# Flat gathers, expert rows turned two tiles ahead, and one selecting matmul for rank offsets, in a two-layer graph network kernel

## The chip, the cores and the metric

The kernel runs on one core of a Trainium2 chip. The metric is the device time of one execution in microseconds (us); the median of several runs is compared. The engines are named PE (TensorE, with PEld for its weight loads), DVE (VectorE), ACT (ScalarE), POOL (GpSimd) and SP (SyncE). Each has its own queue of instructions, and semaphores tie them together.

## What is computed

Two graph layers over 6250 nodes with 256 features, each added to its input and normalized per row. There are 106,250 edges (`src`, `dst`).

The first layer is attention over a hypergraph: an edge's weight is a softmax, over the edges of its source node, of a leaky sum of node and hyperedge projections; weighted rows are summed into hyperedges and from there back into nodes.

```python
xh = (x @ W).reshape(num_nodes, HEADS, OUT_CH)
eh = (hyperedge_attr @ W).reshape(num_edges, HEADS, OUT_CH)
alpha = jax.nn.leaky_relu(jnp.sum(jnp.concatenate([xh[node], eh[edge]], axis=-1) * att, axis=-1), 0.2)
alpha = softmax of alpha over the edges of each node
out_e = segment_sum(Binv[edge] * alpha * xh[node], edge)
out_n = segment_sum(Dinv[node] * alpha * out_e[edge], node)
```

The second is a normalized graph convolution followed by a mixture of 64 experts, two for each row, and a column norm:

```python
m = segment_sum((feats * rsqrt(deg_out))[src], dst) * rsqrt(deg_in)
x = m @ W_gc + b_gc + feats @ W_res + b_res
h1 = gelu(x_rows_of_expert @ w1[e] + b1[e])       # 256 -> 512
h2 = h1 @ w2[e] + b2[e]                           # 512 -> 256
y = x + sum of the two experts' h2, each times its gate
```

## The kernel before

The program is a row of phases, each closed by a barrier of all engines: rank, project, count, softmax, messages_back, first norm, gather, route, dispatch, experts, combine, last norm. Edges are sorted into 49 buckets of 128 nodes, in tiles of 128 edges (928 tiles with the padding); 161 tiles of 128 rows are what the experts work on. There is no scheduler: each engine's queue is written out by hand, with waits on semaphores, and loops (`Fori`) where the body repeats.

**rank** (`phase_rank`, L236 to L322) gives each edge a slot in its bucket, once by source and once by destination. For each of the 49 buckets DVE compares the 832 columns of bucket numbers (`eq`); PE sums them (`column_totals`, L236); after a scan, a second loop over the buckets forms, in two pieces of 512 and 320 columns, the rank inside a column (`upper`, L252) plus the column's offset. The offset is too large for one f16 number and is kept as a low and a high part of 49 rows each, which two matmuls with the selecting matrix `sel` add (L253, L254). DVE then copies the slots where the bucket matches (L307). PE's first matmul waits for all of POOL's constants, `sel` among them (L210, L212).

**messages_back** (`phase_messages_back`) runs over 232 iterations n of Q = 4 tiles, with B = 4 buffers. POOL gathers hyperedge rows by an indirect DMA (L955, into `rowsS`), by indices that DVE casts for each iteration (`idxS`, L1102) together with a one-hot matrix (`ohS`, L1103). PE transposes the one-hot (L983), ACT copies the transposes (L1044) and the nodes' u values of the bucket (`uq`, L1047, each behind a register load), PE gives every edge its u (L995, `pU`). DVE forms the exponents (L1114 to L1118, `lowS`, `zS`), ACT the exponential (L1054), DVE multiplies the gathered rows by the weights (L1123, in place), PE sums them by node (L1008, `pmS`), and DVE adds the sums into the bucket's rows (L1133). DVE's step n is: exponents and multiply of n+1, wait for the sums of n, indices and one-hot of n+4, add of n. PE's step n is: U of n+1, transposes of n+2, sums of n.

**gather** (`phase_gather`) is the same walk for the second layer without attention: DVE casts `idx` (L1320) and forms the one-hot (L1321), POOL gathers rows of `h_table` (L1286), PE sums (L1304), DVE adds (L1337). At its start DVE clears `big2` (L1314), and SP fills `expert_inputs` with zeros (L1274).

**experts** (`phase_experts`) runs over 161 tiles with four buffers of weights and rows. SP loads rows, both weight matrices and a bias row for tile t+4 once the outputs of t are done (L1758 to L1761). PE's step is `hidden(t+1)`, then `outputs(t)`: `hidden` waits for the tile's four loads, transposes the rows (L1783), waits until DVE has copied the transposes (L1842, `xTe`), and runs 8 fp32 matmuls (L1790); ACT applies the gelu (L1827); `outputs` adds the bias as an fp32 matmul of one row (L1799) and runs 4 fp32 matmuls (L1803). DVE copies the result to `ye` (L1848) and POOL stores it (L1863); POOL waits for each store to land before it takes the next.

Of the kernel before, what the change touches and what calls it, by code (L numbers as in the profile page):

```python
# [14 lines left out]
P = 128  # L15
# [109 lines left out]
def phase_rank(nc, k):  # L125

    with ExitStack() as ctx:
        sb = lambda n, s, d: ctx.enter_context(nc.sbuf_tensor(n, s, d))
        ps = lambda n, s, d: ctx.enter_context(nc.psum_tensor(n, s, d))
        sem = k.sem  # L130
        key = sb("key", [P, 2, ECOL], I32)
# [5 lines left out]
        column = sb("one_column", [P, 2 * NTILE - 1], F16)  # L137
        sel = sb("sel", [NTILE, NTILE, P], F16)
        wide1 = sb("wide_ones", [NTILE, ECOL], F32)
        run = sb("run", [NTILE, ECOL], F32)  # L140
        off = sb("off", [NTILE, ECOL], F32)
        offi = sb("offi", [NTILE, ECOL], I32)
        offl = sb("off_low", [NTILE, ECOL], F16)
        offh = sb("off_high", [NTILE, ECOL], F16)
# [4 lines left out]
        base = sb("base", [P, NTILE], F32)  # L149
        basec = sb("base_column", [NTILE, 1], F32)  # L150
# [47 lines left out]
        def _(pool):  # L198
# [10 lines left out]
            pool.memset(column[:, NTILE - 1:NTILE], 1.0).then_inc(s_const, 1)  # L209
            o(pool.memset(sel[:, :, :], 0.0))  # L210

            pool.affine_select(out=sel[:, :, :], in_=sel[:, :, :], compare_op=ALU.not_equal, fill=1.0,  # L212
                               base=0, pattern=[[-1, NTILE], [0, P]], channel_multiplier=1).then_inc(s_const, 1)
# [15 lines left out]
        def _(pe):  # L229
            pe.wait_ge(s_const, 8)  # L230
            pe.wait_ge(s_u16, 1)
            for j in range(2):
                for b in range(NTILE):
                    pe.wait_ge(s_eq, j * NTILE + b + 1)
                    for c, w in halves:
                        last = pe.matmul(T[0:NTILE, c:c + w], column[:, NTILE - 1 - b:2 * NTILE - 1 - b], eq[b][:, c:c + w],  # L236
                                         start=(b == 0), stop=(b == NTILE - 1))
# [5 lines left out]
                pe.matmul(pB[0:NTILE, 1, 0:1], base[0:1, :], k.ones[0:1, 0:1], start=True, stop=True).then_inc(s_bcol, 1)  # L243
                pe.wait_ge(s_off, j + 1)
                for b in range(NTILE):
# [4 lines left out]
                    for c, w in halves:  # L250
                        v = V[:, n % 2, c:c + w]
                        pe.matmul(v, upper16[:, :], eq[b][:, c:c + w], start=True, stop=False)  # L252
                        pe.matmul(v, sel[:, b, :], offl[:, c:c + w], start=False, stop=False)  # L253
                        last = pe.matmul(v, sel[:, b, :], offh[:, c:c + w], start=False, stop=True)  # L254
# [3 lines left out]
        def _(dve):  # L258
            o = k.order.on(dve)
            dve.memset(key[:, :, :], NTILE * P).then_inc(s_kset, 1)  # L260
            dve.wait_ge(s_keys, 64)
            for j in range(2):
# [14 lines left out]
                o(dve.tensor_tensor_scan(run[:, :], wide1[:, :], T[0:NTILE, 0:ECOL], 0.0, ALU.mult, ALU.add))  # L277
                o(dve.tensor_scalar(diag[:, :], k.ident[0:NTILE, 0:NTILE], run[:, ECOL - 1:ECOL], None, ALU.mult))
# [9 lines left out]
                o(dve.tensor_tensor(base[:, :], ends[:, :], tiles[:, :], ALU.subtract))  # L288
                o(dve.tensor_scalar(base[:, :], base[:, :], float(P), -MIDDLE, ALU.mult, ALU.add))
                dve.sem_inc(s_base, 1)  # L290
                dve.wait_ge(s_bcol, j + 1)
                o(dve.tensor_copy(basec[:, :], pB[0:NTILE, 1, 0:1]))

                o(dve.scalar_tensor_tensor(off[:, :], run[:, :], basec[:, :], T[0:NTILE, 0:ECOL], ALU.add, ALU.subtract))
                o(dve.tensor_copy(offi[:, :], off[:, :]))
                o(dve.tensor_scalar(offi[:, :], offi[:, :], 2047, None, ALU.bitwise_and))
                o(dve.tensor_copy(offl[:, :], offi[:, :]))
                o(dve.tensor_tensor(offh[:, :], off[:, :], offl[:, :], ALU.subtract))
# [583 lines left out]
def phase_messages_back(nc, k):  # L882
# [3 lines left out]
    with ExitStack() as ctx:  # L886
# [11 lines left out]
        idx = sb("idxS", [P, B, Q], I32)  # L898
# [47 lines left out]
        def _(pool):  # L946
            bound = pool.to_reg(HCH * P - 1)
            pool.wait_ge(s_tb, 16)
            with pool.Fori(0, NI // B) as i:
                for u in range(B):  # L950

                    pool.wait_ge(s_idx, i * B + u + 1)
                    pool.sem_inc(idle["pool"], 1)
                    for q in range(Q):
                        pool.indirect_dma_start(rows[:, u, q, :], None, k.OEB[:, :],  # L955
                                                bass.IndirectOffsetOnAxis(ap=idx[:, u, q:q + 1], axis=0),
                                                bounds_check=bound).then_inc(s_g[u], 16)
# [72 lines left out]
        def _(act):  # L1030
# [8 lines left out]
            def copy(n, u):  # L1039
                act.wait_ge(s_T, n + 1)  # L1040

                act.wait_ge(s_U, n + 1)
                act.sem_inc(idle["act"], 1)
                act.activation(ohT[:, u % 2, :, :], pO[:, u % 2, :, :], ACT.Copy).then_inc(s_Tc, 1)  # L1044
                for q in range(Q // 2):
                    b = act.value_load(tab[0:1, bass.ds(n * (Q // 2) + q, 1)], min_val=0, max_val=NTILE - 1)
                    act.activation(uq[:, u % 2, q, :, :].rearrange("p s n -> p (s n)"),  # L1047
                                   u3[:, bass.ds(b, 1), :, :].rearrange("p a s n -> p (a s n)"), ACT.Copy).then_inc(s_uq, 1)
# [7 lines left out]
            copy(0, 0)  # L1056
            copy(1, 1)
            exp(0, 0)

            def step(n, u, left):  # L1060
                if left > 1:
# [10 lines left out]
        def _(dve):  # L1072
# [11 lines left out]
            dve.memset(k.big1[:, :, :], 0.0).then_inc(s_z, 1)  # L1084
            dve.wait_ge(s_bc, 1)
# [10 lines left out]
            dve.wait_ge(s_in, loaded)  # L1096
            dve.wait_ge(s_z, 1)

            def prepare(n, u):
                cols = bass.ds(n * Q, Q)  # L1100

# [1066 lines left out]
```

## Time and profile before

| | us |
|---|---|
| median of 3 runs | 8396.32 (8386.88 to 8404.07) |
| profiled execution | 8391.59 |
| its span | 8390.0 |
| messages_back, first to last gather | 1547 |
| gather phase, first to last gather | 1394 |
| rank, first slot loop | 123 |
| experts | some 900 |

The profile is one execution. Its windows view gives each engine's busy time in a stretch, with the number of instructions, the mean granted clock of TensorE (1.00 is 2.4 GHz, 0.50 is 1.2 GHz), the busy share of the DMA engines and what they moved. The view by line groups instructions and says for how long their engine sat idle before them and what ended that. The timeline shows single instructions, with the same in brackets.

### The profile page before, as it was taken

What the parts mean: (1) busy time and instruction counts of PE and PEld (TensorE: products, weight loads), DVE (VectorE), ACT (ScalarE), POOL (GpSimd) and SP (SyncE); (2) the same over time, 40 slices, a digit from 0 to 9 for tenths busy, and PEclk for the clock granted to TensorE, in tenths of its full rate; (3) what the DMA queues carried; (4) which work ended last, traced back from release to release, by engine and by line L of the source; (5) the groups of instructions that cost most, each with busy time, mean ns of one, the idle gap of its engine ahead of it and who ended that gap; (6) DMA issues with size and microseconds to landing.
All of it is one profiled execution on the core that took longest, in us unless ns stands there. A gap on an engine that the chain in (4) does not pass through costs nothing. (4 is left out here: it accounts for less than half of the span.)

```text
span 8390.0 us, 96348 instructions
## 1 busy us (share of the span) xinstructions
PE 4019.6 (48%) x19182; PEld 2473.9 (29%) x19183; DVE 4038.4 (48%) x7542; ACT 2003.0 (24%) x3720; POOL 4434.4 (53%) x4044
## 2 busy tenths in 40 slices
PE   7611110566643333355555552455555570888820
PEld 2110100233310000044444442233333350666620
DVE  5200000899989999945555557322222242111127
ACT  0000000122269999711111111000000021222201
POOL 0277777577745555466666662566666504000042
PEclk6555555899976666667777766666666685999965
DMA  0000000011110000044444444533333501777731
GB/s 9 9 9 8 9 8 1 34 38 39 37 62 28 28 28 28 26 84 82 81 80 81 80 82 71 202 87 87 89 86 87 78 0 65 238 234 235 234 111 44
DMA packets 363033, 612.40 MB, mean 73 GB/s; under 512 B 101060, under 2 KB 233095, under 8 KB 362984
## 3 DMA queue, kind: packets, MB, share of 16 engines
q0 software_dynamic: 159408, 295.77, 16.6%
q1 hardware_dynamic: 196376, 284.10, 10.8%
q10 hardware_dynamic: 7200, 32.03, 1.0%
q8 instruction: 13, 0.21, 0.0%
q14 instruction: 36, 0.29, 0.0%
HBM read 506.74 MB, written 104.90 MB: 73 GB/s over the span
## 5 line engine op out<-in xcount | busy, mean ns | idle before, releaser
L955 POOL DMA_INDIRECT rowsS<-hyperedge_rows,idxS x928 | 996.5, 1074 | 605.2 <-issue 309.3
L108 POOL DMA_INDIRECT slots_by_target<-pay,target_slot x831 | 962.8, 1159 | 662.8 <-PE OE L877 429.1
L1286 POOL DMA_INDIRECT rows<-h_table,idx x928 | 964.1, 1039 | 589.0 <-DVE idx L1320 330.3
L108 POOL DMA_INDIRECT slots_by_source<-pay,source_slot x831 | 882.1, 1061 | 579.3 <-issue 579.3
L1304 PE MATMUL pm<-rows,ohT 128*128 128x257 f32 x1856 | 727.5, 552 | 830.0 <-issue 351.9
L1304 PEld LDWEIGHTS pm<-rows,ohT 128*128 128x128 f32 x1856 | 477.0, 275 | 1080.1 <-issue 997.3
L877 PE MATMUL OE<-Pb,xs 128*32 128x512 f32 (+1 forms) x2352 | 411.4, 864 | 738.8 <-DVE xs L741 504.6
L582 PE MATMUL running<-onehot_edge,onehot_node 128*128 128x512 bf16 (+1 forms) x2784 | 599.7, 363 | 276.3 <-SPq L519 97.8
L1008 PE MATMUL pmS<-rowsS,ohS 128*128 128x256 f32 x1856 | 646.3, 511 | 9.7 <-DVE rowsS L1123 9.5
L722 DVE SCALAR_TENSOR_TENSOR Pb<-negative_b,ai,low 128x1251 f32<-128x1251 f32 x392 | 588.2, 1523 | 15.6 <-ACT low L808 15.6
L1337 DVE TENSOR_TENSOR big<-big,pm 128x257 f32 x464 | 196.4, 423 | 803.1 <-issue 598.2
L729 DVE CUSTOM_DVE_ANT_0 Pb<-Pb,log_counts_in 128x1251 f32<-128x1251 f32 x392 | 562.8, 1456 | 0.0
L562 DVE TENSOR_SCALAR onehot_node<-iota,edges 128x128 bf16<-128x128 f16 x928 | 527.1, 568 | 18.4 <-PEq L586 11.5
L1863 POOL DMA_DIRECT2D expert_outputs<-ye x161 | 87.4, 543 | 837.3 <-issue 427.5
L814 ACT ACTIVATE Pb<-Pb,ntop 128x1251 f32<-128x1251 f32 x392 | 523.7, 1336 | 11.1 <-DVE ntop L729 5.2
L808 ACT ACTIVATE low<-negative_b,ai 128x1251 f32<-128x1251 f32 x392 | 516.7, 1331 | 15.8 <-DVE Pb L722 5.1
L563 DVE TENSOR_SCALAR onehot_edge<-iota,edges 128x1251 bf16<-128x1251 f16 x928 | 518.4, 559 | 2.4 <-issue 2.4
L1008 PEld LDWEIGHTS pmS<-rowsS,ohS 128*128 128x128 f32 x1856 | 481.5, 272 | 97.4 <-issue 10.7
L433 PE MATMUL pX<-W,xT 128*128 128x256 f32 x236 | 120.7, 667 | 786.5 <-issue 785.0
L582 PEld LDWEIGHTS running<-onehot_edge,onehot_node 128*128 128x128 bf16 x2784 | 262.7, 102 | 613.6 <-issue 451.4
L1848 DVE COPY ye<-pY 128x256 f32<-128x256 f32 x161 | 68.4, 425 | 766.3 <-PE pY L1803 766.3
L995 PE MATMUL pU<-uq,ohTS 128*128 128x16 bf16 x2784 | 106.6, 172 | 669.1 <-ACT uq L1047 548.1
(298 smaller groups left out, 6492.1 us busy)
## 6 DMA issues: line engine op xcount, KB each, us to landing
w<-in_L_gnn_w_dram SPq DMA_DIRECT2D x322, 512.0 KB
negative_log_counts<-log_counts ACTq DMA_DIRECT2D x49, 625.5 KB
log_counts_in<-negative_log_counts SPq DMA_DIRECT2D x49, 625.5 KB
expert_inputs<-zeroE SPq DMA_DIRECT2D x23, 896.0 KB
xt<-expert_inputs SPq DMA_DIRECT2D x161, 128.0 KB
expert_outputs<-ye POOLq DMA_DIRECT2D x161, 128.0 KB, 4.4
rowsS<-hyperedge_rows,idxS POOLq DMA_INDIRECT x928
rows<-h_table,idx POOLq DMA_INDIRECT x928
```

The source lines that it names most:

```text
L108: self.pool.indirect_dma_start(self.table[:, :], bass.IndirectOffsetOnAxis(ap=self.slot[:, c:c + 1], axis=0), self.pay[:, c, :], None, bou ...
L562: dve.tensor_scalar(ohn[:, u, q, :], k.iota16[:, 0:P], e[:, 0:1], None, ALU.is_equal).then_inc(s_oh, 1)
L563: dve.tensor_scalar(ohe[:, u, q, :], k.iota16[:, :], e[:, 1:2], None, ALU.is_equal).then_inc(s_oh, 1)
L582: last = pe.matmul(run[:, c:c + w], ohn[:, u, q, :], ohe[:, u, q, c:c + w], start=False, stop=True, skip_group_check=True)
L722: dve.scalar_tensor_tensor(Pb[:, h, :], nb[:, h, :], ai[:, u, h:h + 1], low[:, h % HALF, :], ALU.subtract, ALU.min).then_inc(s_x, 1)
L729: dve.tensor_tensor_reduce(Pb[:, h, :], Pb[:, h, :], lc[:, u, :], 1.0, CEIL, ALU.add, ALU.min, ntop[:, u, h:h + 1]).then_inc(s_m, 1)
L808: act.activation(low[:, h % HALF, :], nb[:, h, :], ACT.Identity, bias=ai[:, u, HEADS + h:HEADS + h + 1], scale=0.2).then_inc(s_low, 1)
L814: act.activation(Pb[:, h, :], Pb[:, h, :], ACT.Exp, bias=ntop[:, u, h:h + 1], scale=-1.0, accum_out=asum[:, u, h:h + 1]).then_inc(s_e, 1)
L955: pool.indirect_dma_start(rows[:, u, q, :], None, k.OEB[:, :], bass.IndirectOffsetOnAxis(ap=idx[:, u, q:q + 1], axis=0), bounds_check=boun ...
L1008: last = pe.matmul(pm[:, (u % 2) * (Q // 2) + g, 0:FEAT], oh[:, u % B, q, :], rows[:, u % B, q, 0:FEAT], start=(q % 2 == 0), stop=(q % 2 = ...
L1286: pool.indirect_dma_start(rows[:, u, q, 0:FEAT], None, k.H[:, :], bass.IndirectOffsetOnAxis(ap=idx[:, u, q:q + 1], axis=0), bounds_check=b ...
L1304: last = pe.matmul(pm[:, (u % 2) * (Q // 2) + g, 0:FEAT + 1], oh[:, u, q, :], rows[:, u, q, :], start=(q % 2 == 0), stop=(q % 2 == 1))
```

## The change

There are four parts. In rank, the low and high parts of the offsets are stacked in one tensor of 113 rows (low in rows 0 to 48, high in rows 64 to 112), so that one matmul with a selecting matrix of two diagonals adds both. In messages_back and the gather phase, all indices are cast at once, POOL's loop becomes flat code that waits for PE's sums of the iteration four before, and the steps of DVE and ACT are put in another order. In experts, the rows have a semaphore of their own, PE transposes those of t+2 ahead of the hidden layer of t+1, and the bias is split into three bf16 parts whose sum is the fp32 value, stored to memory once, loaded per tile and added by one bf16 matmul of three rows.

```diff
@@ phase_rank
-        sel = sb("sel", [NTILE, NTILE, P], F16)
+        sel = sb("sel", [ROWS, NTILE, P], F16)
...
             pool.affine_select(out=sel[:, :, :], in_=sel[:, :, :], compare_op=ALU.not_equal, fill=1.0,
-                               base=0, pattern=[[-1, NTILE], [0, P]], channel_multiplier=1).then_inc(s_const, 1)
+                               base=-HIGH, pattern=[[-1, NTILE], [0, P]], channel_multiplier=1).then_inc(s_const, 1)
...
                         pe.matmul(v, upper16[:, :], eq[b][:, c:c + w], start=True, stop=False)
-                        pe.matmul(v, sel[:, b, :], offl[:, c:c + w], start=False, stop=False)
-                        last = pe.matmul(v, sel[:, b, :], offh[:, c:c + w], start=False, stop=True)
+                        last = pe.matmul(v, sel[:, b, :], offp[:, c:c + w], start=False, stop=True)
@@ phase_messages_back
-            with pool.Fori(0, NI // B) as i:
-                for u in range(B):
-
-                    pool.wait_ge(s_idx, i * B + u + 1)
...
+            pool.wait_ge(s_idx, 1)
+            for n in range(NI):
+                if n >= B:
+
+                    pool.wait_ge(s_mm, (n - B) * (Q // 2) + Q // 2)
+                for q in range(Q):
...
             def step(n, u, left):
+                if left > 2:
+                    buckets(n + 2, u + 2)
                 if left > 1:
                     exp(n + 1, u + 1)
                 if left > 2:
...
+            dve.wait_ge(s_in, loaded)
+            dve.tensor_scalar(idx[:, :], edges[:, :, 1], 0.0, None, ALU.max).then_inc(s_idx, 1)
             dve.wait_ge(s_bc, 1)
...
-            def step(n, u, left, gathered):
-                if left > 1:
+            def step(n, u, gathered, more):
+
+                at = buckets(n - 1)
+                dve.wait_ge(s_mm, n * (Q // 2))
+                dve.sem_inc(idle["dve"], 1)
+                prepare(n + B - 1, u + B - 1)
+                if more:
                     exponents(n + 1, u + 1, gathered)
+                add(n - 1, u - 1, at)
+                if more:
                     weigh(n + 1, u + 1)
-                if left == B:
-
-                    dve.wait_ge(s_mm, n * (Q // 2) + Q // 2)
-                    dve.sem_inc(idle["dve"], 1)
-                    prepare(n + B, u)
-                add(n, u)
@@ phase_gather
+            dve.wait_ge(s_in, loaded)
+            dve.tensor_copy(idx[:, :], edges[:, :, 1]).then_inc(s_idx, 1)
             dve.memset(k.big2[:, :, :], 0.0).then_inc(s_m0, 1)
...
@@ phase_experts
+            sp.dma_start(b2r[:, :], k.b2[:, :]).then_inc(s_in, 16)
             sp.wait_ge(s_in, loaded)
+            sp.wait_ge(s_b2, 1)
+            sp.dma_start(k.b2parts[:, :, :], b2p[:, :, :]).then_inc(s_b2s, 16)
+            sp.wait_ge(s_b2s, 16)
...
-                sp.dma_start(xt[:, u, :], k.xbuf[bass.ds(t * P, P), :]).then_inc(s_ld[u], 16)
+                sp.dma_start(xt[:, u, :], k.xbuf[bass.ds(t * P, P), :]).then_inc(s_lx[u], 16)
...
-                pe.matmul(pY[:, u, 0:FEAT], k.ones[0:1, :], b2[:, w, :], start=True, stop=False)
                 pe.wait_ge(s_g, t + 3)
                 pe.sem_inc(idle["pe"], 1)
+                pe.matmul(pY[:, u, 0:FEAT], ones3[:, :], b2[:, w, :], start=True, stop=False)
...
+            def step(t, u, i, turning, hiding):
+                if turning:
+                    turn(t + 2, (u + 2) % B, i * 16 + (32 if u + 2 >= B else 16))
+                if hiding:
+                    hidden(t + 1, (u + 1) % B, i * 48 + (96 if u + 1 >= B else 48))
+                outputs(t, u)
```

The new `turn` holds the two transposes with their waits (for the rows, and for DVE's copy two tiles before), which `hidden` loses. In the gather phase POOL's code changes as in messages_back, and DVE's `add` waits once for both sums of an iteration.

POOL in messages_back, with what each row waits for (`source_idx_ready` is DVE's cast, `messages_summed` are PE's sums). Before:

```order
L949 UNCONDITIONAL_BRANCH [waits hyperedge_rows_stored]
L949 ISA
L955 DMA rowsS<-hyperedge_rows,idxS 128x264 [waits source_idx_ready]
L955 DMA rowsS<-hyperedge_rows,idxS 128x264 x3
L952 REGISTER_ALU
L955 DMA rowsS<-hyperedge_rows,idxS 128x264 [waits source_idx_ready]
```

After:

```order
L960 DMA rowsS<-hyperedge_rows,idxS 128x264 [waits source_idx_ready,hyperedge_rows_stored]
L960 DMA rowsS<-hyperedge_rows,idxS 128x264 x15
L960 DMA rowsS<-hyperedge_rows,idxS 128x264 [waits messages_summed]
L960 DMA rowsS<-hyperedge_rows,idxS 128x264 x3
L960 DMA rowsS<-hyperedge_rows,idxS 128x264 [waits messages_summed]
```

The first 16 gathers now stand behind one wait, and each later group of four behind PE's sums in place of DVE's cast.

DVE in one step of the loop of messages_back, from the exponents on (`edge_exps_ready` is ACT's exponential). Before:

```order
L1118 TENSOR_SCALAR zS<-zS 128x32 [waits dve_order]
L1122 REGISTER_ALU
L1123 TENSOR_TENSOR rowsS<-rowsS,wS 128x4x256 [waits edge_exps_ready]
L1145 ISA
L1102 ISA [waits messages_summed]
L1102 TENSOR_SCALAR idxS<-edgesS 128x4
L1103 ISA
L1103 TENSOR_TENSOR ohS<-iota,edgesS 128x512
L1127 ISA
L1127 TENSOR_LOAD tabrowS
```

After, from the start of a step:

```order
L1155 ISA
L1114 ISA [waits messages_summed]
L1114 TENSOR_TENSOR ohS<-iota,edgesS 128x512
L1121 REGISTER_ALU
L1122 ISA [waits edge_u_summed]
L1125 SCALAR_TENSOR_TENSOR lowS<-rowsS,pU 128x32 [waits hyperedge_rows_gathered2]
L59 ISA
L1126 TENSOR_TENSOR zS<-rowsS,pU 128x32 [waits dve_order]
```

The wait for the sums moved from behind the multiply to the head of the step; the two adds and then the multiply follow the exponents.

PE in experts, the tiles ahead of the loop and the first step of it. Before:

```order
L1783 MATMUL pTe<-ident,xt 128x128 x2
L1790 MATMUL pH<-xTe,w 128x128 x8
L1808 UNCONDITIONAL_BRANCH
L1808 ISA
L1780 ISA
L1783 MATMUL pTe<-ident,xt 128x128 x2
L1785 REGISTER_ALU
L1790 MATMUL pH<-xTe,w 128x128 x8
```

After:

```order
L1816 MATMUL pTe<-ident,xt 128x128 x4
L1828 MATMUL pH<-xTe,w 128x128 x8
L1854 UNCONDITIONAL_BRANCH
L1854 ISA
L1813 ISA
L1816 MATMUL pTe<-ident,xt 128x128 x2
L1822 ISA
L1823 REGISTER_ALU
L1824 REGISTER_ALU
L1828 MATMUL pH<-xTe,w 128x128 x8
```

Two tiles (four transposes) are turned before the first hidden layer, so the pair in a step belongs to the tile after the one whose hidden layer follows it.

## Rows read from the trace of the kernel before

**Rows 1.** Windows of five stretches: start and end, length, busy time of each engine.

```profile
core 0: us, PE busy (x) PEld busy (x) DVE busy (x) ACT busy (x) POOL busy (x), PEclk, DMA share, GB/s
47.00:170.00 123.00, 123.00 (x291) 22.57 (x291) 53.29 (x49) 0.00 (x0) 0.00 (x0) 0.50 0.00 0
...
3577.00:5124.00 1547.00, 873.77 (x5506) 681.89 (x5504) 808.79 (x2064) 291.32 (x917) 996.53 (x928) 0.73 0.47 81
5283.00:6677.00 1394.00, 719.53 (x1838) 472.21 (x1839) 383.63 (x922) 0.00 (x0) 963.96 (x928) 0.64 0.37 98
...
7133.00:7140.00 7.00, 4.72 (x20) 4.11 (x21) 0.85 (x2) 0.70 (x1) 0.00 (x0) 0.56 1.07 368
...
7300.00:7600.00 300.00, 256.74 (x1505) 207.79 (x1504) 42.04 (x108) 77.29 (x226) 29.20 (x54) 1.00 0.75 234
```

**Rows 2.** Timeline of PE in the slot loop: start, duration, engine, line, operation.

```profile
82.98 0.61 PE L253 MATMUL slots_by_bucket<-off_low,sel 49*128 49x512 f16 x1
...
83.38 0.63 PE L254 MATMUL slots_by_bucket<-off_high,sel 49*128 49x512 f16 x1
...
84.33 0.45 PE L253 MATMUL slots_by_bucket<-off_low,sel 49*128 49x320 f16 x1
...
84.57 0.47 PE L254 MATMUL slots_by_bucket<-off_high,sel 49*128 49x320 f16 x1
```

**Rows 3.** Timeline of POOL at the start of rank.

```profile
9.50 5.93 POOL L212 TENSOR_SCALAR_AFFINE_SELECT sel<-sel 49x6272 f16<-49x6272 f16 x1
```

**Rows 4.** Timeline at the start of messages_back: gathers 1, 8, 17, one multiply.

```profile
3577.03 1.07 POOL L955 DMA_INDIRECT rowsS<-hyperedge_rows,idxS  x1 [54.75 <-issue]
...
3585.99 1.23 DVE L1123 TENSOR_TENSOR rowsS<-rowsS,wS 128x1024 f32<-128x1024 f32 x1 [0.38 <-ACT wS L1054]
3586.34 1.77 POOL L955 DMA_INDIRECT rowsS<-hyperedge_rows,idxS  x1 [0.30 <-issue]
...
3600.21 1.01 POOL L955 DMA_INDIRECT rowsS<-hyperedge_rows,idxS  x1 [0.30 <-issue]
```

**Rows 5.** POOL by line in 3600:5100 and 5300:6670: busy, mean, idle before, releasers.

```profile
L955 POOL DMA_INDIRECT rowsS<-hyperedge_rows,idxS x897 | 962.3, 1073 | 537.8 <-DVE idxS L1102 291.8 <-issue 246.0
...
L1286 POOL DMA_INDIRECT rows<-h_table,idx x912 | 947.6, 1039 | 421.3 <-issue 254.7 <-DVE idx L1320 166.6
```

**Rows 6.** Timeline of one restart of POOL in messages_back.

```profile
4382.35 0.17 DVE L1102 TENSOR_SCALAR idxS<-edgesS 128x4 int32 x1 [2.11 <-remote]
...
4382.47 0.47 PE L995 MATMUL pU<-uq,ohTS 128*128 128x16 bf16 x12 [2.35 <-ACT uq L1047]
...
4383.31 1.01 POOL L955 DMA_INDIRECT rowsS<-hyperedge_rows,idxS  x1 [2.18 <-DVE idxS L1102]
```

**Rows 7.** Timeline of DVE at the start of the gather phase.

```profile
5271.73 10.55 DVE L1314 MEMSET big<- 128x12593 f32 x1 [2.57 <-issue]
```

**Rows 8.** Experts, 7160:8000: the copy to `ye` by line, the store's own view.

```profile
L1848 DVE COPY ye<-pY 128x256 f32<-128x256 f32 x150 | 63.7, 425 | 716.4 <-PE pY L1803 716.4
...
  POOL expert_outputs L1863: 753.8, 149
...
DMA to landing us min/median/max: 2.4/4.5/5.9
```

**Rows 9.** Timeline of PE in one tile of experts.

```profile
7604.01 2.02 PE L1790 MATMUL pH<-xTe,w 128*128 128x128 f32 x16 [0.72 <-DVE xTe L1842]
...
7605.96 0.69 PE L1799 MATMUL pY<-b,ones 1*128 1x256 f32 x2
...
7606.58 1.99 PE L1803 MATMUL pY<-w,hT 128*128 128x256 f32 x8
...
7608.41 0.38 PE L1783 MATMUL pTe<-ident,xt 128*128 128x128 f32 x2
...
7609.76 2.02 PE L1790 MATMUL pH<-xTe,w 128*128 128x128 f32 x16 [0.96 <-DVE xTe L1842]
```

**Rows 10.** A late U in messages_back (timeline); project's matmuls by line (page).

```profile
4300.52 0.19 DVE L1114 SCALAR_TENSOR_TENSOR lowS<-rowsS,pU 128x32 f32<-128x32 f32 x1 [6.99 <-remote]
...
L433 PE MATMUL pX<-W,xT 128*128 128x256 f32 x236 | 120.7, 667 | 786.5 <-issue 785.0
```

## What the change was predicted to do

> **What bounds the kernel now.** I read the stages by windows first, since the phases run one after another behind barriers and each has another limit; then, inside a stage, the groups by line (which engine idles, and on whom), and last the timeline of one step. The sum is made against the profiled execution, 8391.6 us (span 8390.0); the median shown is 8396.3, 4.7 us above it, which is less than the runs shown differ among themselves. A difference of 0.2% (17 us) is about what can be told from none.
>
> Four stages are touched [rows 1]. In **rank**, the loop that makes slots keeps PE busy for 123.00 of 123.00 us while DVE is busy 53.29 of them: PE is the limit, at a granted clock of 0.50, the 1.2 GHz level. In **messages_back** 928 gathers take 1547 us, in 232 iterations of four: 6.67 us per iteration. In the **gather** phase 928 take 1394 us, 6.01 per iteration. There POOL is busy only 64% and 69%; what it waits for decides. In **experts** PE is busy 256.74 of 300 us at full clock with the DMA engines at 0.75: PE and the waits inside its chain.
>
> **Rank.** One 832-column pass per bucket goes. Of the six matmuls per bucket the low ones start 0.40 us (512 columns) and 0.24 us (320) before the next [rows 2], so 0.64 us x 98 buckets = 63 us. What binds then is still PE: 123 us hold 49 buckets' worth of copies, 2.51 us per bucket, and 1.87 stay above the DVE copy of 53.29/49 = 1.09. Added on POOL, ahead of the constants that PE waits for before its first matmul, is a second pass over `sel`; the present one takes 5.93 us [rows 3]. I count it whole, with 1 us for the small copies, since PE's first matmul waits for POOL; it could be hidden only if DVE's comparisons were later. -63 + 7 = **-56** (bounds -50 to -63).
>
> Here the rows and a rule stand apart. The Trainium skill (TensorE: Matmul & The Clock Gate, What's actually happening) says that the slow clock is the default and that matmul activity releases it; the row of a PE with no idle time at 0.50 does not agree. If the loop did go to 2.4 GHz, DVE's copy would bind at 1.09 and the loop would lose 98 x (2.51 - 1.09) = 139 us in place of 63; that is a rival below.
>
> **messages_back.** Unhindered, POOL issues a gather per 1.32 us: 1.01 of work and 0.30 of issue. A gather that starts inside DVE's multiply of `rowsS` (1.23 us) is stretched to 1.77; so the first 16 back-to-back gathers take 23.18 us, 1.45 each, 5.80 per iteration [rows 4]. Since the multiply stays, 5.80 is the floor I count with; 4 x 1.32 = 5.28 is the outer bound. Of the idle time in the steady part, 291.8 us is put down to DVE's `idxS`, before 135 gathers, against 246.0 of plain issue [rows 5].
> What makes POOL wait is a chain. DVE casts indices for n+4 only after it has finished the exponents and the multiply of n+1 and then seen the sums of n. While it works through this POOL has two iterations to issue. The change casts all indices once, so POOL waits for the sums of n itself and has three, 5.8 us more of cover. One restart shows the rest [rows 6]: the cast starts at 4382.35, the next gather at 4383.31. Also the U matmuls (4382.47) wait 2.35 us for ACT's second `uq` copy; with those copies ahead of the exponential, and the register loads ahead of the waits, they no longer follow the transposes. DVE's new first wait, for the sums of n-1, holds all of DVE's queue, on which ACT's exponential and PE's sums wait in turn; that is one step later than the sums it needs anyway, so I cost it at nothing as long as PE finishes sums within a step; if it does not, the cost is the slower rival.
> With most stalls gone I take 5.86 per iteration (5.80 and a few stalls): 232 x (6.67 - 5.86) = 188 us less, 1 us for the cast of 928 columns at the start (the memset below takes 10.55 us for 12,593 columns): **-187**. Bounds: if stalls stay and each restart loses only the hop over DVE, some 0.45 us of that 0.96 (between DVE's own 0.17 and the whole), 135 x 0.45 = 61; at 5.28 it is -322, with nothing to support it but single gathers, so the end I take is -270, most of the 291.8 us of idle time.
>
> **Gather phase.** The cast is moved ahead of the 10.55 us memset [rows 7], so the first gather can start some 9 us sooner; I take 8, since the zero fill fills the DMA engines then. Afterwards 166.6 us are idle on `idx` against 254.7 of issue [rows 5]. The old order here already left three iterations of cover, so only the hop goes: about 110 restarts x 0.45 = 50. **-58** (bounds -30 to -165, the second with all the 166.6 us gone).
>
> **Experts.** 150 tiles in 840 us are 5.60 us per tile [rows 8]. In one tile [rows 9] the hidden layer runs 7604.01 to 7605.96 (1.95), the bias to 7606.58 (0.62), the outputs to the next transposes at 7608.41 (1.83), and from those to the next hidden layer at 7609.76 pass 1.35, of which 0.96 is the wait for DVE's copy `xTe` (0.72 a tile earlier). Transposing two tiles ahead leaves the transposes' own 0.38. The bias as one bf16 matmul with 3 rows in place of two fp32 passes takes between 0 and 0.31 (half); I take 0.15. Sum 1.95 + 0.15 + 1.83 + 0.38 = 4.31; I take 4.40 for what DMA costs. Loads must then move 234 GB/s x 5.60 / 4.40 = 298 GB/s; the first loads moved 368 with nothing else going on [rows 1]. `xt` for t+4 is now needed about a period after its issue, where it had two and more; it is first in SP's queue, ahead of both weights. 161 x 1.20 = 193 less; the start gains a load, five DVE operations on 64 rows (each at most the 0.425 of `ye`'s copy), a store and its landing (2.4 at best [rows 8]) before the first tile: +6. **-187** (bounds -90 to -220).
>
> Sum: 8391.6 - 56 - 187 - 58 - 187 = 7903.6, **7,904 us**. Loop branches that go away and one unrolled loop tail I cost at nothing, hidden behind POOL and PE.
>
> **The rivals.**
> *The stores bind experts.* POOL waits for each store's landing before it issues the next; in 149 of 150 cases a store waited for the store before, and the landing takes 4.5 us at the median, 5.9 at most [rows 8]. Landing and restart together are the present pace. Against it: DVE's copy into `ye` never waits for a free buffer, its 716.4 us of idle time end with PE's `pY`. So stores now follow PE with slack, and landings range down to 2.4. If landing stays at about 4 under denser loads, the pace is 5.0: 161 x 0.60 saved, 97 us less gain, about **8,000**. The Trainium skill (DMA: Bandwidth & Descriptors, SWDGE vs HWDGE vs iDMA) says that a DMA engine feeds software and hardware queues apart and goes round them in turn, by which a store would not have to wait for the loads' queue; a span of landings from 2.4 to 5.9 us for equal stores speaks for waiting all the same, so I leave this rival its chance. 18%.
> *Only the hop goes.* PE's results come late while POOL streams: a `lowS`, which waits for its U and its gathers, stood 6.99 us, and the row names no instruction that released it [rows 10]. If sums come only when POOL pauses, three iterations of cover are used up too: messages_back -61 in place of -188, so about **8,030**. 15%.
> *More is hidden.* Both gather phases reach POOL's floor (-270, -165): 8391.6 - 56 - 270 - 165 - 187, about **7,715**. 7%.
> *The clock rises in rank*: 76 us below the forecast, **7,828**. 3%.
> *Slower: a POOL that never pauses holds PE back.* In project POOL issues its scatters from flat code, and there 236 matmuls stand idle 785.0 us that no releaser explains, 3.33 us each [rows 10]. One such step per iteration on top of 5.80 makes 9.13 in messages_back: 232 x (9.13 - 6.67) = +571, and 8391.6 - 56 + 571 - 58 - 187 gives about **8,660**. It decides from 302/232 = 1.3 us, that is a pace of 7.97, since the other parts save 301. Against it: the first 16 gathers are just such a stretch, and sums were formed in them. 4%.
>
> **How the numbers follow.** The forecast, with its own spread of about 7,800 to 7,980, has 52%, the rivals 47%, 1% for none of these. Range: 7,720 to 8,110: it takes in the first two rivals, which may come together (8,130 at worst), and nearly reaches the floor. Faster 0.94, same 0.02, slower 0.04.
>
> **What would show it.** Rank: 196 matmuls fewer and some 1.9 us per bucket at clock 0.50. messages_back: 5.8 to 5.9 per iteration, POOL's idle time nearly all issue; wrong if long waits before gathers remain about as many, now for `pmS`. Gather phase: a first gather before the memset's end. Experts: 4.3 to 4.5 per tile, no wait of `pH` for `xTe`; wrong if DVE's `ye` copy waits for POOL's store, or PE's transposes for a DMA. The forecast fails most likely by what PE does while gathers stream.

## The result and the profile after

The changed kernel took 7960.5 us (median of 8 runs, 7941.6 to 7975.7) against 8396.8 for the kernel before on the same chip: a ratio of 0.9479, 95% interval 0.9465 to 0.9493, 436 us less. The forecast was 7,904, so 57 us of the 493 did not come. The sum hides more than that: of four terms one was too small by 81 us, two were too large by 60 and 100. That the total came within 57 us is in part luck: what came in rank beyond the forecast made up for half of what was missing in the other two.

The phases follow one another behind barriers, so each can be measured by its first and last instruction. (The profiled execution took 7973.7 us, its span 7972.0.)

| phase | before | after | difference | forecast |
|---|---|---|---|---|
| rank | 337.4 | 200.7 | -137 | -56 |
| messages_back | 1616.6 | 1489.4 | -127 | -187 |
| gather | 1424.6 | 1364.5 | -60 | -58 |
| experts | 912.0 | 824.5 | -88 | -187 |

Windows of the changed kernel, columns as in [rows 1]: the first slot loop of rank, messages_back, gather, the middle of experts.

```profile
53.70:106.05 52.35, 45.48 (x196) 16.08 (x196) 51.05 (x49) 0.00 (x0) 0.00 (x0) 0.95 0.00 0
...
3437.00:4855.00 1418.00, 855.36 (x5522) 643.20 (x5523) 781.64 (x1841) 261.56 (x921) 1052.21 (x927) 0.77 0.52 89
5007.00:6345.00 1338.00, 658.10 (x1833) 455.64 (x1834) 349.92 (x689) 0.00 (x0) 961.35 (x926) 0.71 0.39 104
...
7100.00:7400.00 300.00, 267.24 (x1628) 226.54 (x1628) 47.51 (x122) 88.79 (x259) 32.65 (x61) 0.97 0.84 265
```

The slot loop, 123 us at a granted clock of 0.50 before, takes 52 at 0.95, and DVE, not PE, is the engine with next to no idle time. Its copies stand back to back (60 of the 98 in the row):

```profile
L312 DVE COPY_PREDICATED slotf<-big,slots_by_bucket 128x832 f32<-128x832 int16 x60 | 62.2, 1085 | 1.5 <-PE slots_by_bucket L257 1.4
```

POOL by line over the steady parts (3440:4840 and 5030:6350), against [rows 5]. `issue` is idle time in which the engine waited for nothing that the profile shows; `remote` is a wait whose end the profile puts down to no instruction of this core:

```profile
L960 POOL DMA_INDIRECT rowsS<-hyperedge_rows,idxS x922 | 1047.3, 1136 | 354.9 <-issue 250.8 <-remote 57.0 <-PE pmS L1013 47.1
...
L1311 POOL DMA_INDIRECT rows<-h_table,idx x909 | 943.4, 1038 | 370.3 <-issue 255.2 <-remote 83.4 <-PE pm L1329 31.6
```

In messages_back the idle time that is not issue fell from 291.8 to 104.1 us, but a gather now takes 1136 ns in the mean instead of 1073: 205 of them are stretched beyond 1.1 us, 110 were before. From the first gather to the last the pace went from 6.67 to 6.08 us per iteration (5.86 forecast), in the gather phase from 6.01 to 5.78. From gather to gather messages_back lost 137 us; behind its last gather the phase takes 34 us where it took 25, as POOL is further ahead by then.

Experts by line (6830:7580), against [rows 8]:

```profile
L1828 PE MATMUL pH<-xTe,w 128*128 128x128 f32 x2391 | 308.6, 284 | 84.2 <-DVE xTe L1897 81.9 <-ACT hT L1873 1.1
...
L1903 DVE COPY ye<-pY 128x256 f32<-128x256 f32 x149 | 63.3, 425 | 633.2 <-POOLq L1925 618.0 <-PE pY L1840 15.2
...
L1838 PE MATMUL pY<-b,ones 3*128 3x256 bf16 x150 | 42.9, 286 | 0.0
```

DVE's copy to `ye` waited for PE before (716.4 us); now 618.0 us of its idle time end with POOL (L1925, where POOL gives a buffer back after a landing). The pace is 750/149 = 5.03 us per tile. One tile in the timeline shows the loop:

```profile
7201.04 0.54 POOL L1922 DMA_DIRECT2D expert_outputs<-ye  x1 [5.56 <-DVE ye L1903]
...
7205.06 0.38 PE L1816 MATMUL pTe<-ident,xt 128*128 128x128 f32 x2
...
7206.75 0.42 DVE L1903 COPY ye<-pY 128x256 f32<-128x256 f32 x1 [5.82 <-POOLq L1925]
7207.09 0.41 DVE L1897 COPY xTe<-pTe 128x256 f32<-128x256 f32 x1
7207.57 0.54 POOL L1922 DMA_DIRECT2D expert_outputs<-ye  x1 [5.99 <-DVE ye L1903]
7207.65 2.02 PE L1828 MATMUL pH<-xTe,w 128*128 128x128 f32 x16 [2.20 <-DVE xTe L1897]
```

PE's outputs are ready when its next transposes start, at 7205.06. DVE copies them only at 7206.75, when the store issued at 7201.04 has landed and a buffer is free; `xTe` stands behind that copy in DVE's queue, and PE's hidden layer behind `xTe`, 2.20 us idle. The store that goes out at 7207.57 belongs to the copy before: the page names DVE as its releaser, yet it left 0.82 us after the copy started, as both were let go by the same landing. That makes one store in flight at a time the suspect for the pace; the first experiment tests it.

### The profile page after: what moved, and what is told of

The parts are those of the page before. It is cut to its first block and busy times, and to the rows that moved or that the text cites. A ratio compares the mean times of both kernels' runs of the same rounds, so it can differ in the third digit from the quotient of the medians.

```text
span 7972.0 us, 92230 instructions
## 1 busy us (share of the span) xinstructions
PE 3727.7 (47%) x18825; PEld 2394.3 (30%) x18826; DVE 3970.0 (50%) x7089; ACT 1971.0 (25%) x3720; POOL 4496.0 (56%) x4046
## 5 line engine op out<-in xcount | busy, mean ns | idle before, releaser
L960 POOL DMA_INDIRECT rowsS<-hyperedge_rows,idxS x928 | 1053.5, 1135 | 411.2 <-issue 252.3
L1329 PE MATMUL pm<-rows,ohT 128*128 128x257 f32 x1856 | 669.0, 522 | 828.3 <-issue 574.9
L1013 PE MATMUL pmS<-rowsS,ohS 128*128 128x256 f32 x1856 | 624.1, 496 | 62.0 <-DVE rowsS L1134 33.2
L1345 DVE TENSOR_TENSOR ohT<-iota,edgesT 128x512 f32<-128x512 f32 x232 | 160.6, 693 | 834.3 <-issue 516.3
L1013 PEld LDWEIGHTS pmS<-rowsS,ohS 128*128 128x128 f32 x1856 | 447.5, 253 | 175.2 <-issue 97.1
L882 PEld LDWEIGHTS OE<-Pb,xs 128*32 128x32 f32 x2352 | 110.1, 162 | 1036.0 <-issue 1036.0
```

The lines of the kernel that those rows point to most:

```text
L882: last = pe.matmul(OE[CH * j:CH * j + CH, g, c:c + w], xs[:, h, :], Pb[:, h, c:c + w], start=False, stop=True, skip_group_check=True)
L960: pool.indirect_dma_start(rows[:, n % B, q, :], None, k.OEB[:, :], bass.IndirectOffsetOnAxis(ap=idx[:, n * Q + q:n * Q + q + 1], axis=0), ...
L1013: last = pe.matmul(pm[:, (u % 2) * (Q // 2) + g, 0:FEAT], oh[:, u % B, q, :], rows[:, u % B, q, 0:FEAT], start=(q % 2 == 0), stop=(q % 2 = ...
L1329: last = pe.matmul(pm[:, (u % 2) * (Q // 2) + g, 0:FEAT + 1], oh[:, u, q, :], rows[:, u, q, :], start=(q % 2 == 0), stop=(q % 2 == 1))
```

## The experiments

Each kernel differs from the changed kernel, or where said from the kernel before, by the edit shown (`...` marks code left out). Phase lengths are from the profiles. Freed stores, eight buffers and the copy ahead of the exponential were run four times each, the others once. In the three kernels whose messages_back is the changed kernel's own it took 1485.0 to 1489.4 us, so a difference of 5 us there tells nothing.

**Freed stores.** Four output buffers, and POOL waits for the store before instead of the one it has just issued:

```diff
-        y = sb("ye", [P, 2, FEAT], F32)
+        y = sb("ye", [P, 4, FEAT], F32)
...
                 pool.dma_start(k.ybuf[bass.ds(t * P, P), :], y[:, u, :]).then_inc(s_st[u % 2], 16)
-                pool.wait_ge(s_st[u], stored)
-                pool.sem_inc(s_yfree, 1)
+            store(0, 0)
+            with pool.Fori(0, (MT - 1) // 4) as i:
+                for v in range(4):
+                    store(i * 4 + (1 + v), (1 + v) % 4)
+                    pool.wait_ge(s_st[v % 2], i * 32 + (v // 2 + 1) * 16)
+                    pool.sem_inc(s_yfree, 1)
```

> The changed kernel with four output buffers and with POOL waiting, after each store, for the landing of the store before it instead of that store's own; nothing else differs. Theory (one store in flight binds experts at 5.03 us per tile): DVE's copy to ye no longer waits for POOL, the pace becomes PE's own 4.3 to 4.5, experts fall from 825 to 715 to 740 us, total 7,850 to 7,880. Rival (the loads' DMA traffic sets the pace, and long landings are its sign): the pace stays at 4.9 to 5.0, PE then waits for loads, total within 20 us of the changed kernel.

Measured: 7828.5 us, ratio to the kernel before 0.9338 (0.9322 to 0.9353), experts 691.0 us. A window and two lines (6830:7500):

```profile
7100.00:7400.00 300.00, 299.01 (x1931) 260.50 (x1931) 56.16 (x144) 105.44 (x306) 38.31 (x71) 1.00 0.98 313
...
L1828 PE MATMUL pH<-xTe,w 128*128 128x128 f32 x2454 | 300.1, 275 | 0.1
...
L1903 DVE COPY ye<-pY 128x256 f32<-128x256 f32 x155 | 65.9, 425 | 521.8 <-PE pY L1840 521.8
```

PE is busy 299.01 of 300 us, and the 81.9 us of waiting for `xTe` are gone. The copies to `ye` start from 6807.2 to 7472.5 us, 160 steps of 4.16 us: PE's own work. (The window of the two lines ends after the last copy.) The theory holds, experts end below its 715 to 740 us, and no kernel of the study that does the whole work is clearly faster. The DMA engines, loads and stores together, carry 313 GB/s at a share of 0.98, so the loads were not what bound at 5.03, but little is left there. The edit frees buffers and allows a second store in flight together; which of the two is needed was not parted.

The same edit on the kernel before:

> The kernel before with the same four output buffers and two stores in flight; nothing else differs. Theory (before, PE's chain set 5.57 us per tile and the stores followed with slack): experts stay at 900 to 912 us. Rival (each store was already released by the landing of the one before, so the stores were the bound there too): experts fall by 50 us or more.

Measured: 8382.4 us, experts 913.1. Nothing came, so before, PE's chain did set 5.6 us, though every store was released by the landing of the store before. By lines (7150:7990) the releaser of the stores moved to DVE, while DVE's copy waited for PE exactly as long as in [rows 8]:

```profile
L1863 POOL DMA_DIRECT2D expert_outputs<-ye x150 | 81.0, 540 | 758.0 <-DVE ye L1848 729.1 <-DMA expert_outputs<-ye 21.2 <-issue 7.7
L1848 DVE COPY ye<-pY 128x256 f32<-128x256 f32 x150 | 63.7, 425 | 716.4 <-PE pY L1803 716.4
```

**The bias again in fp32**, on freed stores:

```diff
-                pe.matmul(pY[:, u, 0:FEAT], ones3[:, :], b2[:, w, :], start=True, stop=False)
+                pe.matmul(pY[:, u, 0:FEAT], k.ones[0:1, :], b2[:, w, :], start=True, stop=False)
...
```

> The kernel with freed stores, but the bias added again by one fp32 matmul of one row (the split of the bias at the start is left in place, unused). Theory (with the stores freed PE binds, and the fp32 bias costs it 0.62 us against some 0.2): about 0.4 us per tile more, experts 55 to 75 us longer than with freed stores alone. Rival (something other than PE binds with freed stores): less than 20 us.

Measured: experts 752.2, 61 us more than 691.0: 0.38 us per tile, as the theory had it. In the changed kernel itself little of that could show, since its pace was not PE's.

**Selecting matmuls of 113 rows, still two of them**, on the kernel before:

```diff
-        sel = sb("sel", [NTILE, NTILE, P], F16)
+        sel = sb("sel", [113, NTILE, P], F16)
-        offl = sb("off_low", [NTILE, ECOL], F16)
-        offh = sb("off_high", [NTILE, ECOL], F16)
+        offl = sb("off_low", [113, ECOL], F16)
+        offh = sb("off_high", [113, ECOL], F16)
...
+            o(dve.memset(offl[:, :], 0.0))
+            o(dve.memset(offh[:, :], 0.0))
```

> The kernel before with only this: the selecting matrix and the low and high offsets have 113 rows, of which the added 64 are zero; still six matmuls per bucket, same columns. Theory A (PE's clock rose in the changed kernel's slot loop with the rows of the selecting matmuls, not with their number): the loop is granted 0.9 to 1.0 and takes 1.2 to 1.5 us per bucket, rank falls from 337 to 210 to 240 us. Theory B (the clock rose because a third of the columns went): the loop stays at 0.50 and 2.5 us per bucket, rank stays at 337 to 342 us.

Measured: rank 212.1 us, total 8264.5 in one run.

```profile
50.00:110.00 60.00, 55.70 (x286) 24.26 (x284) 52.77 (x50) 0.00 (x0) 0.00 (x0) 0.98 0.00 1
```

The six matmuls per bucket, with the same columns, ran at 0.98 where the row of before shows 0.50, and 125 of the 137 us came without any matmul taken away: theory A. The single pass is worth only the rest, because at this clock DVE's copy is nearly the bound already: a bucket takes 1.25 us with six matmuls and 1.07 with four, where the copies' records of 1.09 us stand end to end.

**Flat gathers alone**, on the kernel before (the indices cast once, POOL's flat code, DVE's and ACT's steps in the old order):

```diff
-            with pool.Fori(0, NI // B) as i:
-                for u in range(B):
-                    pool.wait_ge(s_idx, i * B + u + 1)
+            pool.wait_ge(s_idx, 1)
+            for n in range(NI):
+                if n >= B:
+                    pool.wait_ge(s_mm, (n - B) * (Q // 2) + Q // 2)
...
```

> The kernel before with two edits in messages_back: all indices cast at once, and POOL's flat gathers that wait for the sums of four iterations before. DVE's and ACT's steps keep the old order. Messages_back was 1,617 us before and 1,489 with the whole change. Theory (one iteration more of cover is the gain): 100 us or more of the 127 come, 1,490 to 1,515 us. Rival (the order of DVE and ACT brings most, flat gathers only the hop over DVE, about 60 us): 1,545 to 1,565 us.

Measured: messages_back 1517.3 us, 99 of the 127 us, 2 us outside the theory's span. By difference, the new order of DVE and ACT brings the other 28.

**The cast back in DVE's step**, on the changed kernel:

```diff
             def prepare(n, u):
+                dve.tensor_scalar(idx[:, bass.ds(n * Q, Q)], edges[:, bass.ds(n * Q, Q), 1], 0.0, None, ALU.max).then_inc(s_idx, 1)
...
-                if n >= B:
-                    pool.wait_ge(s_mm, (n - B) * (Q // 2) + Q // 2)
+                pool.wait_ge(s_idx, n + 1)
...
```

> The changed kernel, but in messages_back DVE again casts the four index columns of an iteration at the head of its step, right behind the wait for the sums, and POOL (still flat code) waits for that cast. Theory (what delayed gathers was that the cast stood behind the exponents and the multiply): 1,490 to 1,520 us, the changed kernel's 1,489 plus at most 73 restarts times 0.45 us. Rival (POOL must not depend on DVE at all): 1,560 us or more.

Measured: messages_back 1544.0 us, 55 more than the changed kernel and between both expectations. POOL's waits on the cast came back (161.7 us on `idxS`). 0.24 us per iteration is more than the hop times the restarts that I had counted with; what the rest is was not separated.

**A multiply of 32 of the 256 features** in messages_back (the other features stay unweighted):

```diff
-                r = rows[:, u % B, :, 0:FEAT].rearrange("p q (h c) -> p q h c", c=CH)
+                r = rows[:, u % B, :, 0:CH].rearrange("p q (h c) -> p q h c", c=CH)
...
```

> The changed kernel, but DVE's multiply in messages_back covers 32 of the 256 features of the gathered rows, the rest stay unweighted. Theory (a gather that meets the multiply is held up, 205 of 928 for 115 us in all, and POOL sets the pace): mean gather 1.03 to 1.06 us in place of 1.135, messages_back 60 to 110 us shorter. Rival (PE's sums set the pace, POOL's stretched gathers fill waiting time): gathers get shorter, but POOL waits for sums instead, messages_back less than 25 us shorter.

Measured: messages_back 1498.8 us, 9 more. POOL by line (3440:4840):

```profile
L960 POOL DMA_INDIRECT rowsS<-hyperedge_rows,idxS x914 | 932.9, 1021 | 467.1 <-issue 230.2 <-remote 133.6 <-PE pmS L1013 103.4
```

The gathers got shorter, 1021 ns in place of 1136, and the waits for sums (`remote` and `pmS`) grew by as much and more, from 104 to 237 us. The rival holds: the stretched gathers had been filling time in which POOL would have waited.

**Eight buffers** in messages_back and the gather phase, on freed stores (`Q, B = 4, 4` becomes `Q, B = 4, 8` in both):

> The kernel with freed stores, with eight buffers instead of four in messages_back and in the gather phase (rows and one-hot matrices, so POOL may run eight iterations ahead of PE's sums); nothing else differs. Theory (the 74 us and 93 us by which long waits before gathers exceed plain issue are sums that come late by a few us, and more cover hides them): messages_back 50 to 74 us shorter than 1,485, the gather phase 60 to 93 us shorter than 1,359, total about 7,690. Rival (PE gets its sums done only when POOL pauses, whatever the cover): POOL runs further ahead and then waits as much, each phase within 20 us, total 7,800 to 7,840.

Measured: 7830.9 us (ratio to before 0.9332, 0.9316 to 0.9347), messages_back 1484.9 and gather 1360.0 against 1485.0 and 1358.6. With twice the cover POOL still waits for sums nearly as it did (in messages_back 83 us against 99 with freed stores alone): the rival again. What it waits for in both phases is the rate at which sums get done, not leave to run further ahead.

**The copy ahead of the exponential** in ACT's step, on freed stores:

```diff
-                if left > 1:
-                    exp(n + 1, u + 1)
                 if left > 2:
                     copy(n + 2, u + 2)
+                if left > 1:
+                    exp(n + 1, u + 1)
```

> The kernel with freed stores, and in ACT's step of messages_back the copy of the transposes of n+2 stands ahead of the exponential of n+1 instead of behind it. PE's U matmuls stood 326 us waiting for that copy. Theory (the chain from exponents over exponential and copy to the next U sets the pace of 6.1 us per iteration): messages_back 60 to 200 us shorter than 1,485. Rival (what is late there is PE's own completion, not ACT's order): within 25 us.

Measured: 7837.4 us, messages_back 1489.9. ACT's order is not it.

**One gather of four** in both phases once the buffers are filled (three tiles of four keep old rows; the counts of landings waited for follow):

```diff
-                for q in range(Q):
+                for q in range(Q if n < B else 1):
```

> The changed kernel, but in messages_back and in the gather phase POOL issues only the first of an iteration's four gathers once the four buffers have been filled; the other three tiles keep old rows. All work of PE, DVE and ACT stays. Theory S (PE gets its work done late because gathers stream): the pace falls below 5.0 us per iteration in messages_back and below 4.0 in the gather phase, so 1,489 to under 1,250 and 1,364 to under 1,000. Theory P (the chain over PE, DVE and ACT takes 6 us by itself): messages_back stays at 5.6 to 6.1 us per iteration; the gather phase, with no chain over ACT, falls to PE's and DVE's 3 to 4.

Measured: messages_back 999.7 us, 3.99 per iteration; gather 732.7, 3.08 per iteration. Windows of both:

```profile
3440.00:4100.00 660.00, 483.01 (x3895) 361.31 (x3896) 543.66 (x1304) 180.33 (x653) 217.61 (x174) 0.97 0.17 36
4600.00:5100.00 500.00, 328.48 (x1325) 237.78 (x1325) 239.13 (x496) 0.00 (x0) 187.34 (x166) 1.00 0.15 43
```

With the same work on PE, DVE and ACT, the step takes 3.99 us instead of 6.08: theory S. That is below even the 4 x 1.32 = 5.28 that POOL needs for four gathers, so of the 2.1 us between the two POOL's own time is 1.3, and 0.8 are left to explain (in the gather phase 0.5: 5.78 less 5.28). PE is granted 0.97 and 1.00 here, 0.77 and 0.71 in the changed kernel.

**Narrow gathers**: four per iteration, a quarter of the bytes (from wrong places of the table).

> The changed kernel, but each gather moves 66 columns in place of 264 (64 in place of 256 in the gather phase) once the buffers have been filled, from wrong places of the same table; the number of gathers and their descriptors stays. If the bytes written hold PE back: 80 us or more shorter in each of the two phases, near what fewer gathers give. If it is the issuing of the gathers: each phase within 30 us of the changed kernel.

Measured: messages_back 1483.7, gather 1360.9: nothing. And **half-height gathers**: four per iteration, 64 of the 128 rows of a tile.

> The changed kernel, but each gather in messages_back and the gather phase fetches 64 of the tile's 128 rows once the buffers have been filled; the other 64 keep old rows. The number of gathers and all work of the other engines stay. With one gather of four the paces were 3.99 and 3.08 us per iteration, with four 6.08 and 5.77, and with a quarter of the bytes 6.05. If the rows that a gather asks for count (its descriptors): about half way or lower, 4.5 to 5.2 in messages_back and 3.8 to 4.6 in the gather phase. If each gather costs PE the same whatever it fetches: 5.8 to 6.1 and 5.4 to 5.8.

Measured: messages_back 1457.4 us (5.99 per iteration), gather 1341.9 (5.71), on a chip where the kernel before took 8350.6 us, 0.5% less than elsewhere. A gather of half the rows still takes POOL 1.07 us in the mean, so the pace could not fall to the 4.5 of the expectation; of the 0.8 us above POOL's own time 0.1 went. So neither the bytes nor the rows that a gather asks for matter much; four gathers per iteration cost nearly the same whatever they fetch.

## Why the prediction was right and wrong

**Rank: the clock.** The step that failed is "what binds then is still PE", with 1.87 us per bucket at 0.50. The granted clock rose, DVE's 1.085 us copy took over, and the two loops lost 143 us where 63 were counted; the 6 us for the second pass over `sel` came (PE's first matmul moved from 17.4 to 23.5 us). This was one of the rivals, with 3%, worked out as 139. I had asked only what a pass fewer does at the old clock, and not that the passes which stay have 113 rows where they had 49; the run with 113 rows and nothing taken away shows that this edit did it. The Trainium skill's rule (TensorE: Matmul & The Clock Gate, What's actually happening), that the slow clock is the default and activity releases it, is not by itself borne out by a loop that had PE busy for all of 123 us at 0.50; what the same loop did after the edit, 0.98, fits it.

**Experts: the stores.** The chain on PE was the right one and costed a little too high: 4.31, taken as 4.40, where a tile with freed stores (7203.33 to 7207.47) shows 1.88 + 0.21 + 1.83 + 0.22 = 4.14 and the mean is 4.16. The transposes, taken at 0.38, cost 0.22; the bias saved 0.38 of the 0.47 counted. (The 234 GB/s of [rows 1], read there as the loads', holds the stores too.) What failed is "stores now follow PE with slack". They did before, as the freed stores on the kernel before show (nothing gained), but landing and restart together were already as long as a tile, and a faster PE used the slack up: that rival, at a pace of 5.0, is what happened (5.03). It was given 18%. The sign that I read the wrong way is [rows 8]: DVE's idle time told who was last then, and 149 of 150 stores waiting for the store before told who would be next. A wait that stands behind another wait is free only until the first is shortened. Since with one store in flight the pace hangs on each landing, the phase also varies: 785 to 843 us among the kernels here whose experts are the same, against 691 to 693 with freed stores.

The rule weighed there, that a DMA engine goes round software and hardware queues in turn (DMA: Bandwidth & Descriptors, SWDGE vs HWDGE vs iDMA, in the Trainium skill), would have freed this rival of its chance. With the stores freed the DMA engines move 313 GB/s and the median landing of a 128 KB store is 5.2 us (2.9 to 6.3); the last two stores, issued 11 us and more behind the last load, land in 2.0. Stores do wait under the loads' traffic, in turn or not.

**messages_back: the sums, not the gathers.** The mechanism forecast, one iteration more of cover in place of DVE's cast, is right in kind: more cover and no cast, which the run with flat gathers does not part, bring 99 of 127 us. The term mis-sized is the pace, 5.86 forecast and 6.08 measured (51 us), with some 10 us more behind the last gather; and the reason given for 5.80 as a floor (gathers stretched by the multiply) is wrong here: without the stretch the pace stays, so POOL alone is not the bound. The sign named for being wrong came: long waits before gathers are 101 where they were 135, now for the sums. The rival "only the hop goes" (61 us) saw the limit, sums that come late while POOL streams, and understated the gain; putting the cast back cost 55. **Gather** came out at 60 for 58, 10 at the start and some 50 after; eight buffers show that there too the sums set what is left.

**The slower rival** pointed at the right thing with far too high a price. Gathers do keep the step from its 3.99 us, by 2.1 us for three more gathers, of which 0.8 are not POOL's own time, against the 3.33 assumed; and the kernel before issues the same four per iteration, so the change did not pay for it anew.

**What stays open** is how gathers slow the step beyond POOL's own time. Bytes, rows asked for, DVE's multiply, buffers and ACT's order are out, or worth no more than 0.1 us. Two things fit. PE's results may be held up while POOL issues. Or POOL's pace leaves PE idle, the granted clock falls, and PE's step grows: in the kernel before the same eight sums took 3.62 us at one place (4383.68, clock 0.50) and 1.89 a little later (4388.66, clock 1.00).

In the mean the second is worth less than this pair suggests. By the windows shown PE is busy 3.67 us per iteration in the changed kernel (855.36/1418 of 6.08) and 2.92 with one gather of four (483.01/660 of 3.99): 0.75 of the 2.1 us, while PE's idle time grows by 1.3. And the first is seen without the second. In the changed kernel, in a stretch with a granted clock of 1.00 (4098 to 4104), four transposes end at 4099.20 by the profile's model; ACT, free since 4102.33, gets them only at 4104.63:

```profile
4098.57 0.63 PE L988 MATMUL pO<-ident,ohS 128*128 128x128 f32 x4
...
4104.63 0.60 ACT L1058 ACTIVATE ohTS<-pO 128x512 bf16<-128x512 f32 x1 [2.30 <-remote]
```

It is no single case: by the semaphore events in the traces the U matmuls of messages_back are reported done 2.2 us (median) after their modelled end in the changed kernel, and 0.2 us with one gather of four. So results do come late while gathers are issued, at full clock too. What holds them, and how the 0.8 us divides between that and the clock, was not tried; a kernel that keeps PE busy with idle matmuls in these phases would part the two. By the Trainium skill (SBUF — State Buffer, Who interferes with whom) PE never waits for another engine at the SBUF's ports; no run here shows where the late results are held.

## What to carry to other kernels

When an edit shortens the engine that is last, look for waits whose length already equals the period, even where nobody seems to wait for them: here one store in flight took 133 of 221 us of the gain back, and two more buffers with a second store in flight returned them. Before costing fewer passes at the clock shown, ask what in the edit could change the clock. And a stretched or idle feeder is no bound until taking the stretch away shortens the phase.

## What was not expected

Padding the selecting matrices with zero rows, which adds no work that counts, made the two slot loops 125 us shorter together, by the clock alone (0.50 to 0.98). A gather with half the rows or a quarter of the bytes costs the step nearly as much as a whole one. Both phases ran at the same pace with POOL allowed four or eight iterations ahead. And PE's results reached the other engines microseconds after their modelled end as long as four gathers were issued per iteration.
